# A gated block with quantised cross product and ternary feed-forward: TensorE's stages rolled into loops, and the last column block in 256-column matmuls

**Profiler page.** How to read it: one execution, slowest core, us unless ns; L and a number is a source line. 1 busy time by engine, 2 the same in 40 slices (tenths; PEclk the granted TensorE clock), 3 DMA queues, 4 the chain that set the end, 5 groups by cost and what they waited for, 6 DMA issues and landing times.

```text
span 154.3 us, 1995 instructions; the slowest of 8 cores (152.8 to 154.3 us)
## 1 busy us (share of the span) xinstructions
PE 94.1 (61%) x673; PEld 62.5 (40%) x673; DVE 89.8 (58%) x210; ACT 79.6 (52%) x118; POOL 4.5 (3%) x10
## 2 busy tenths in 40 slices
PE   0000698037999996566448655756476647676674
PEld 0000343035788884454336434544322112233253
DVE  0776898989489967447375365553654231243253
ACT  3077995556068766355454455535545243325453
POOL 1001008000000000000000000000000000000000
PEclk9999999955699999999999999999999999999999
DMA  5999999999999999999999999999999999999982
GB/s 171 260 278 308 341 327 331 319 357 350 312 359 357 297 342 348 329 338 350 342 357 333 342 346 338 329 321 350 319 314 310 342 357 332 350 329 331 331 285 82
DMA packets 8795, 49.44 MB, mean 320 GB/s; under 512 B 977, under 2 KB 1873, under 8 KB 3794
## 3 DMA queue, kind: packets, MB, share of 16 engines
q1 hardware_dynamic: 8786, 49.32, 96.1%
HBM read 48.80 MB, written 0.52 MB: 320 GB/s over the span
## 4 chain that ended last, share of the span: by engine, by line
DMA 58%; PE 20%; issue 10%; ACT 5%; DVE 5%; POOL 1%; POOLq 0%; DVEq 0%
DMA stage<-in_down 41%; DMA stage<-in_gate_up 17%; PE ps L293 11%; PE ps L263 6%; ACT w L340 3%; PE ps L315 2%; PE ps L273 1%; DVE x_row L573 1%; DVE stats L422 1%; ACT a_q L355 1%; ACT aT L360 1%; PE ps L252 1%; DVE gate L479 0%; ACT y_parts L376 0%; DVE y L580 0%
## 5 line engine op out<-in xcount | busy, mean ns | idle before, releaser
L293 PE MATMUL ps<-xT,w 128*128 128x256 f16 x448 | 54.5, 281 | 20.8 <-ACT w L340 19.9
L340 ACT CAST w<-stage 128x1024 f16<-128x1024 int32 (+5 forms) x53 | 45.7, 866 | 41.2 <-DMA stage<-in_down 21.8
L468 DVE CAST w<-stage 128x1024 f16<-128x1024 int32 (+5 forms) x53 | 30.7, 581 | 50.0 <-DMA stage<-in_down 25.2
L293 PEld LDWEIGHTS ps<-xT,w 128*128 128x128 f16 x448 | 43.7, 101 | 31.5 <-ACT w L340 13.1
L315 PE MATMUL ps<-w,hid 128*128 128x512 f16 (+1 forms) x112 | 23.8, 354 | 13.0 <-DVE w L468 11.8
L315 PEld LDWEIGHTS ps<-w,hid 128*128 128x128 f16 x112 | 9.7, 97 | 27.0 <-DVE w L468 18.1
L395 ACT ACTIVATE silu<-gate,gs_eff 128x128 f32<-128x128 f32 x28 | 9.7, 394 | 16.8 <-DVE gate L479 16.8
L323 ACT ACTIVATE stage<-stage,x_row,der 128x1024 f32<-128x1024 f32 x8 | 9.5, 1232 | 4.4 <-DMA stage<-in_ctx 4.4
L479 DVE TENSOR_REDUCE up<-ps 128x256 f32<-128x512 f32 x14 | 9.6, 685 | 2.6 <-PE ps L293 2.2
L252 PE MATMUL ps<-ident,a_q 128*128 128x128 f16 x8 | 1.0, 308 | 15.7 <-ACT a_q L355 15.7
L479 DVE TENSOR_REDUCE gate<-ps 128x256 f32<-128x512 f32 x14 | 9.5, 680 | 0.0
(11 more groups left out here) (69 smaller groups left out, 41.1 us busy)
## 6 DMA issues: line engine op xcount, KB each, us to landing
stage<-in_gate_up SPq DMA_DIRECT2D x28, 1024.0 KB, 24.1
stage<-in_down SPq DMA_DIRECT2D x7, 1024.0 KB, 27.4
stage<-in_ctx SPq DMA_DIRECT2D x4, 1024.0 KB, 12.6
stage<-in_down SPq DMA_DIRECT2D x5, 768.0 KB, 24.6
stage<-in_down SPq DMA_DIRECT2D x4, 384.0 KB, 18.0
stage<-in_down SPq DMA_DIRECT2D x4, 256.0 KB, 10.1
x_row<-in_x SPq DMA_DIRECT2D x1, 543.5 KB, 4.0
stage<-in_down SPq DMA_DIRECT2D x2, 192.0 KB, 10.2
```

The costliest lines, as they stand in the source:

```text
L293: mm = pe.matmul(ps[:, bank + a, j * 2 * P:(j + 1) * 2 * P], weights[:, a, k, :], xT[:, k, :, :].rearrange("p m c -> p (m c)"), start=(k = ...
L340: nc.scalar.copy(w16[:, ring_slot(p), mine], stage[:, (p + CTX_SLOTS) % STAGE, mine]).then_inc(act_cast, 1)
L468: V.tensor_copy(w16[:, ring_slot(p), mine], stage[:, (p + CTX_SLOTS) % STAGE, mine]).then_inc(dve_cast, 1)
```

**Old kernel.**

| | before |
|---|---|
| device time, median (range) | 156.4 us (156.22 to 156.85) |
| the profiled execution's own time | 155.66 us |
| its span on the slowest core, from first to last instruction | 154.3 us |
| TensorE busy (matmuls) | 94.1 us, 61% |
| VectorE, ScalarE busy | 89.8 us, 79.6 us |
| instructions of all engines in the span | 1995 |
| bytes moved by DMA, mean rate | 49.44 MB, 320 GB/s |
| of them instruction fetch (two queues) | 0.11 MB |
| chain that ended last | DMA 58%, PE 20%, issue 10% |

**Computes.**

```python
def reference(x, ctx_4096, g_xattn, g_ffn, ...):          # x: 2 x 512 x 1024
    x = x + tanh(g_xattn[0]) * fake_quant(layernorm(x)) @ fake_quant(ctx_4096)
    h = layernorm(x)                                       # 1024 wide
    gate_out = h @ (gate_t.astype(f32) * gate_s[:, None]).T    # gate_t, up_t: 3584 x 1024 of -1, 0, 1 (int32)
    up_out = h @ (up_t.astype(f32) * up_s[:, None]).T
    hidden = silu(gate_out) * up_out
    return x + tanh(g_ffn[0]) * (hidden @ (down_t.astype(f32) * down_s[:, None]).T)   # down_t: 1024 x 3584
```

**Change tried.** TensorE's gate and up stage becomes two nested loops, whose body does one pair of PSUM banks (two pieces) with the ring slot and the banks addressed from a register. TensorE takes its semaphores down as it uses them, so that each wait is for 1. The down blocks of 512 and 384 columns become loops over pieces with the first and the last piece outside. SyncE waits for `stage_free`, which TensorE raises for each piece once it has waited for both of its casts. The turned block stays unrolled, and one matmul takes the high and the low part as 256 columns where there were two of 128; VectorE adds the two halves in two operations. TensorE's program has 479 instructions for 1,378.

```diff
@@ sync_program
-                    sp.wait_ge(act_cast, before + 1)
-                    sp.wait_ge(dve_cast, before + 1)
+                    sp.wait_ge(stage_free, before + 1)
@@ tensor_program
-            for f in range(FT):
-                g, j = divmod(f, GROUP)
...
+            def rounds(count):
+                return nc.Fori(0, count, engines=bass.OrderedEngineSet([mybir.EngineType.PE]))
+
+            pe.sem_inc(bank_free, PSUM_SLOTS)
+            with rounds(GROUPS // PSUM_SLOTS):
+                with rounds(PSUM_SLOTS) as pair:
+                    pe.wait_ge(bank_free, 1)
+                    pe.sem_inc(bank_free, -1)
+                    for j in range(GROUP):
+                        weights = w16[:, bass.ds(pair * GROUP + j, 1), :].rearrange(
+                            "p s (a k m) -> p (s a) k m", a=2, k=KT)
+                        for a, cast in ((0, act_cast), (1, dve_cast)):
+                            sums = ps[:, bass.ds(pair * 2 + a, 1), j * 2 * P:(j + 1) * 2 * P]
+                            pe.wait_ge(cast, 1)
+                            pe.sem_inc(cast, -1)
+                            if a == 1:
+                                pe.sem_inc(stage_free, 1)
+                            for k in range(KT):
+                                mm = pe.matmul(sums.rearrange("p b n -> p (b n)"), weights[:, a, k, :],
+                                               xT[:, k, :, :].rearrange("p m c -> p (m c)"),
+                                               start=(k == 0), stop=(k == KT - 1))
+                        mm.then_inc(piece_used, 1)
+            def down_piece(tiles, multiply):
+                pe.wait_ge(dve_cast, 1)
+                pe.sem_inc(dve_cast, -1)
+                for t in range(tiles):
+                    if t == tiles // 2:
+                        pe.wait_ge(act_cast, 1)
+                        pe.sem_inc(act_cast, -1)
+                        pe.sem_inc(stage_free, 1)
+                    mm = multiply(t)
                 mm.then_inc(piece_used, 1)
...
+            pe.wait_ge(hid_lo, GROUP)
+            for b, (_, _, nf) in enumerate(DOWN_BLOCKS[:-1]):
...
+                down_piece(nf, in_rows(b, slot, f, first=True))
+                between = len(whole) - (1 if halves else 2)
+                with rounds(between) as i:
+                    down_piece(nf, in_rows(b, i + (slot + 1), i * nf + nf))
+                if halves:
+                    slot, f, tiles = halves[0]
+                    with rounds(len(halves) - 1) as i:
+                        down_piece(tiles, in_rows(b, i + slot, i * tiles + f))
+                slot, f, tiles = mine[-1]
+                down_piece(tiles, in_rows(b, slot, f, last=tiles))
...
-                    for part in range(2):
-                        turn = b == len(DOWN_BLOCKS) - 1
-                        mm = pe.matmul(ps[:, DOWN_BANK[b], 0:width],
-                                       weights[:, t, :] if turn else hid[:, f, part, :],
-                                       hid[:, f, part, :] if turn else weights[:, t, :],
-                                       start=(f == 0 and part == 0), stop=(f == FT - 1 and part == 1))
+                    return pe.matmul(ps[:, DOWN_BANK[last], 0:2 * P], weights[:, t, :],
+                                     hid[:, f, :, :].rearrange("p c m -> p (c m)"),
+                                     start=(f == 0), stop=(f == FT - 1))
@@ vector_program, finish_turned
-                V.scalar_tensor_tensor(outT[:, :], ps[:, DOWN_BANK[-1], 0:P], turned_eff[:, :], x1T[:, :],
+                step(V.scalar_tensor_tensor(x1T[:, :], ps[:, DOWN_BANK[-1], 0:P], turned_eff[:, :], x1T[:, :],
+                                            ALU.mult, ALU.add))
+                settle()
+                V.scalar_tensor_tensor(outT[:, :], ps[:, DOWN_BANK[-1], P:2 * P], turned_eff[:, :], x1T[:, :],
                                        ALU.mult, ALU.add).then_inc(last_out_ready, 1)
```

More of the change, by code:

```diff
@@ L183, in flamingo_block @@
         piece_used = sem("piece_used")
+        stage_free = sem("stage_free")
         bank_free = sem("bank_free")
@@ L279, in tensor_program @@
             pe.wait_ge(xT_lo, 2)
-            for f in range(FT):
-                g, j = divmod(f, GROUP)
[L284 to L295, removed]
-                mm.then_inc(piece_used, 1)
@@ new lines, in down_piece, with in_rows, multiply @@
+            def down_piece(tiles, multiply):
[7 more added lines that the diff above has]
+                    mm = multiply(t)
+                mm.then_inc(piece_used, 1)
+            def in_rows(b, slot, f, first=False, last=0):
+                width, nf = DOWN_BLOCKS[b][1:]
+                def multiply(t):
+                    for part in range(2):
+                        mm = pe.matmul(ps[:, DOWN_BANK[b], 0:width],
+                                       hid[:, bass.ds(f + t, 1), part, :].rearrange("p f m -> p (f m)"),
+                                       w16[:, bass.ds(slot, 1), t * width:(t + 1) * width].rearrange("p s n -> p (s n)"),
+                                       start=(first and t == 0 and part == 0), stop=(t == last - 1 and part == 1))
+                    return mm
+                return multiply
@@ new lines, in tensor_program @@
+            pe.wait_ge(x1T_ready, 1)
+            pe.wait_ge(hid_lo, GROUP)
+            for b, (_, _, nf) in enumerate(DOWN_BLOCKS[:-1]):
+                mine = [(ring_slot(FT + i), jj * nf + first, tiles)
+                        for i, (owner, jj, first, tiles) in enumerate(DOWN) if owner == b]
+                whole = [m for m in mine if m[2] == nf]
+                halves = [m for m in mine if m[2] != nf]
+                slot, f, _ = mine[0]
+                down_piece(nf, in_rows(b, slot, f, first=True))
[8 more added lines that the diff above has]
+                down_piece(tiles, in_rows(b, slot, f, last=tiles))
@@ L300, in tensor_program @@
+            last = len(DOWN_BLOCKS) - 1
             for i, (b, jj, first, tiles) in enumerate(DOWN):
+                if b != last:
+                    continue
                 p = FT + i
[L302 to L312, removed]
-                    for part in range(2):
-                        turn = b == len(DOWN_BLOCKS) - 1
-                        mm = pe.matmul(ps[:, DOWN_BANK[b], 0:width],
-                                       weights[:, t, :] if turn else hid[:, f, part, :],
-                                       hid[:, f, part, :] if turn else weights[:, t, :],
-                                       start=(f == 0 and part == 0), stop=(f == FT - 1 and part == 1))
@@ L319, in tensor_program, with multiply @@
-                mm.then_inc(piece_used, 1)
+                weights = w16[:, ring_slot(p), 0:piece_words(p)].rearrange("p (f n) -> p f n", n=P)
+                def multiply(t):
+                    f = jj * DOWN_BLOCKS[last][2] + first + t
+                    return pe.matmul(ps[:, DOWN_BANK[last], 0:2 * P], weights[:, t, :],
+                                     hid[:, f, :, :].rearrange("p c m -> p (c m)"),
+                                     start=(f == 0), stop=(f == FT - 1))
+                down_piece(tiles, multiply)
```

**Predicted.** The prediction took input transfers to bound the kernel from 57 to about 149 us, leaving only the tail on the path: 156.4 + 0.45 - 0.15 = 156.7 us, range 155.8 to 158.4.

**Outcome.** New time over old: 1.043, so slower.

| | before | after |
|---|---|---|
| device time, median (range) | 156.62 us (156.22 to 157.18) | 163.4 us (162.62 to 163.70) |
| ratio, 95% interval | | 1.043 (1.0405 to 1.0454) |
| span of the slowest core | 154.3 us | 162.0 us |
| TensorE busy (matmuls) | 94.1 us | 109.3 us |
| executed instructions of all engines in the span | 1995 | 2748 |

What follows compares the result with a forecast made beforehand.

Steps and rivals of the forecast that it cites:

- Transfers bound the kernel from 57 to 149 us: Most of the kernel: input transfers set the pace, with a DMA share of 0.98 to 1.00 at 323 to 341 GB/s.
- about 1 us of slack a piece: Gate and up stage: a piece arrives every 3.1 us and TensorE takes 2.1 us for one while catching up.
- Register operations, two semaphore updates a piece and 26 turns: TensorE's loops: these additions cost some tenths of a microsecond each, inside the slack, so they don't move the end.
- Nine slots cover the later release by TensorE: Staging: slots come free one to four pieces later in the catch-up; piece 11 lands at 57.3 us, its slot's release suffices.
- At the end TensorE is within a microsecond of the casts: End of the kernel: with several microseconds of transfers queued too, the last pieces land as before.
- The tail costs 0.45 us: After the last matmuls, which end about as before: a second VectorE addition, 0.35 us, and about 0.1 us of wait between.
- Less instruction traffic: Instruction fetching: the shorter program may give back 0.1 to 0.2 us; the sum took off 0.15 us.
- The way to the other side: Looped 384-column down pieces: if a turn stopped TensorE about 1.5 us, about 160 us; slower by over 0.5% given 0.30.

**Why the prediction was wrong.**

The forecast was 156.7 us, no change; the kernel took 163.4 us, 4.3% more. The main cause: the loops made TensorE's own instruction stream its limit. A gate and up piece takes 3.05 us, where the written-out stage needs 1.75 us when the casts are ahead (16 matmuls at 109 ns), and arrivals allow 3.1 us. TensorE keeps the backlog with which the stage begins, needs 84.6 to 84.7 us for the stage on every core instead of 70.4 to 76.6, goes slowly through the looped down pieces too, and ends at 159.6 instead of 152.3 us on the slowest core. With all loops written out and nothing else changed the kernel took 157.8 us (1.4% over before); with the down loops alone written out 157.4 us; with gate and up in a loop of fixed addresses and the down loops kept 160.1 us. So the lag of gate and up lengthens the kernel only because the looped down pieces can't win it back.

Point by point:

- *Transfers bound the kernel from 57 to 149 us, and TensorE has about 1 us of slack a piece.* Right for the kernel before. But that slack is what wins back the pieces that land before TensorE starts: the kernel before spent 22 us on it, from 36.3 to 58.2 us. The prediction counted it as free.
- *Register operations, two semaphore updates a piece and 26 turns cost some tenths of a microsecond each, inside the slack.* This is the step that failed, in the size of the term: no row stood behind it, and the charges came to 1.3 us a piece, which used up the slack. In gate and up a turn of two pieces takes 6.1 us instead of 2 x 1.75, 2.6 us more. By the weight loads about 0.6 us of it is a step of about 128 instead of 109 ns, 32 times, with a register operation of 46 ns ahead of every load; each turn has 0.9 to 1.2 us of idle loader and each other half piece 0.2 to 0.5 us, with the semaphore operations among them. The prediction counted two semaphore updates a piece; the kernel does three, and one more a turn. One of them, TensorE's raise for the release of a staging slot, was alone worth 0.15 us a piece: without it (and with the casts releasing the slots) the kernel took 159.6 us, and with it put back, waited for by nobody, 163.2 us.
- *Nine slots cover the later release by TensorE.* Held: with the casts releasing the slots again and TensorE's work kept, the time stayed at 163.2 us, though the transfers were nearly done at 150 us. The drop of the transfer rate after 140 us in the changed kernel looks like starvation but follows from TensorE being late.
- *At the end TensorE is within a microsecond of the casts.* Wrong, as a result of the second point: its last matmul came 2.3 us after the last cast, and the casts themselves had waited for it. Where the casts released the slots and TensorE kept its work, ScalarE was done at 152.0 us, as before, and TensorE 7.2 us later.
- *The tail costs 0.45 us.* The wide matmuls and the second addition alone cost 0.0 to 0.6 us (156.41 against 156.15 us), as forecast. Its 0.1 us for the wait between the additions had no row; it measured 0.02 to 0.03 us. With TensorE's counted-down semaphores and the release, the written-out kernel's tail was 1.1 us longer.
- *Less instruction traffic gives back 0.1 to 0.2 us.* The fetched bytes fell from 0.11 to 0.06 MB; no run shows this term or isolates what the fall was worth.
- *The way to the other side: 1.5 us a turn in the looped pieces of 384 columns, 160 us.* The place was right for a part of the loss: with gate and up cured and the down loops kept the kernel took 160.1 us. That the number agrees is partly luck, as a looped piece of 384 columns cost 0.9 to 1.0 us more than its matmuls took before (1.71 against 0.82 us, and 2.46 against 1.47), not 1.5. The rest is the lag of gate and up, the stage thought safe: with the down loops written out it was won back, and with both stages in loops it was added, to 163.4 us.

A row that would have warned: in the kernel before, 16 matmuls with 16 weight loads take 1.92 us, so one load and one matmul every 109 ns. An extra instruction of 40 to 50 ns per matmul is not small beside that. The Trainium skill, "TensorE: Matmul & The Clock Gate", section "Wait — 56ns, not 53.3ns?", gives the step of warm matmuls as columns over 2.4 GHz plus about 2.5 ns, which for 256 columns is an estimate of 109 ns; the trace agrees, with 109 ns at a granted clock of 1.00. And the record of a semaphore operation here is 51 ns, while taking one away shortened the stage by 0.15 us a piece. The Trainium skill, "Perfetto Trace Analysis", section "Sequencer-only Instruction (DRAIN, etc)", says that the profile holds only the execution of such an instruction and neither its wait nor the passing on of its update; the runs fit that, with 51 ns shown and three times as much paid, but don't show where the rest goes.

What stays open: register addresses and turns weren't tried apart. Gate and up with fixed addresses also had half as many turns, and its weight loads ran through these without a gap, so a turn isn't dear by itself; how the 2.6 us of a turn are shared out rests on the gaps between the weight loads alone. Code fetched again at each turn is not behind these gaps: the instruction queues moved 6 packets (0.06 MB) in the whole span, and gate and up alone has 14 turns. Open too is why the same semaphore operations cost nothing visible in the written-out catch-up (1.75 us a piece at a granted clock of 1.00, as in the kernel before): that TensorE has instructions queued ahead there, which the looped stage lacks, was only argued.

**What to carry to other kernels.**

Before rolling an engine's program into loops, write down its step per instruction (here 109 ns) and count the register operations, semaphore updates and branches that come between. Their records are not their prices: 46 ns recorded made a step about 19 ns longer here, and 51 ns recorded cost 150. So time one looped piece, compare it with the pace of arrivals, and ask what the slack between the two was being used for. An engine that begins a stage with a backlog needs its slack. Fixed addresses and a body that goes once round all slots (here four pieces) kept the gate and up stage at full speed in a loop (13 pieces without a gap); loops right ahead of the end leave nothing to recover with.

**What the runs showed that was not expected.**

- Taking out one semaphore raise by TensorE shortened its looped stage by 0.15 us each time (80.4 instead of 84.7 us, on all eight cores), three times the raise's record of 51 ns; in written-out code with the same operations the pieces came 1.75 us apart at a granted clock of 1.00, as without them.
- Every weight load with an address from a register had an operation of its own (46 ns) ahead of it, and the loads came about every 128 instead of 109 ns at a granted clock of 1.00.
- A turn of the loop with register addresses left the loader idle for 0.9 us, and 1.2 us where the outer loop turned too, though the records of the branches are only 149 and 207 ns (medians). In the loop with fixed addresses no turn left a gap while the casts were ahead.
